# Attention: requests for inputs ahead of the store, five buffers, new orders on the engines, keys' stacking issued by ScalarE's queue

### Which function is being tuned?

```python
def _L0_xattn_ref(queries, keys, values, Wq, bq, Wk, bk, Wv, bv, Wo, bo):
    q = (queries @ Wq + bq).reshape(N, L, H, D)      # H = 16 heads, D = 8
    k = (keys @ Wk + bk).reshape(N, S, H, D)
    v = (values @ Wv + bv).reshape(N, S, H, D)
    sm = jnp.einsum('nlhd,nshd->nlhs', q, k) / math.sqrt(D)
    sm = jax.nn.softmax(sm, axis=1)
    attn = jnp.einsum('nlhs,nshd->nlhd', sm, v).reshape(N, L, H * D)
    return attn @ Wo + bo

x = x + jnp.tanh(g_xattn[0]) * _L0_xattn_ref(_layernorm(x, axis=-1), ctx_1024, ctx_1024, ...)
x = x + jnp.tanh(g_ffn[0]) * _L0_ffn_ref(_layernorm(x, axis=-1), ...)
x = x + jnp.tanh(g_xattn[1]) * _L1_xattn_ref(_layernorm(x, axis=-1), ctx_1024, ctx_1024, ...)
x = x + jnp.tanh(g_ffn[1]) * _L1_ffn_ref(_layernorm(x, axis=-1), ...)
```

### What was edited?

It does seven things, all in the attention:

- SyncE's queue requests x, ctx and the raw expert weights before the store of the group's queries and keys, in the loop's order, where these requests followed the stacking.
- The three transfers that fill KS are issued by ScalarE's queue (stack_keys), at the end of step (i, 1), after ScalarE has waited for the store.
- x16 has five buffers instead of four, and x's halves are made one group earlier on ScalarE (x_high at t = 3 for i + 3).
- TensorE: v_proj, centre, k_proj and q_proj stand at other places within their steps.
- ScalarE: ctx's high half, the key's high half, V's evacuation, the splitting of weights and the root move to other steps or places.
- GpSimd: the halving runs one tile ahead and stands last; the low half of x stands first, of ctx at t = 0.
- VectorE: the sums run one tile later, right before the inverse; the key's low half goes before the query's.

```diff
--- before.py
+++ after.py
@@ -29,7 +29,7 @@
 WC0 = F0 + FC * D
 RC0 = WC0 + FC + 1
 KTOP = 2 * T
-ERING, ZRING, VRING, XRING = 4, 2, 3, 4
+ERING, ZRING, VRING, XRING = 4, 2, 3, 5
 HB = H // 2
 XC = D + E0
 OC = 128
@@ -187,21 +187,18 @@
                     for hh in range(HQ):
                         a = 32 * var_ + DH * hh
                         nc.sync.dma_start(QM[a:a + DH, p, :, hh, :], src[hh]).then_inc(stacked[p], 16)
-                for var_, half in enumerate((0, 0, 1)):
-                    src = scratch[p, 1, half].rearrange("(g r) t -> r g t", g=QG)
-                    nc.sync.dma_start(KS[32 * var_:32 * var_ + 32, p, :, :], src).then_inc(stacked[p], 16)
 
             for i in range(-4, G):
-                if has(i + 1):
-                    stack(i + 1)
+                if 0 <= i < len(chunks):
+                    need(sp, wf_lo, i - 1)
+                    nc.sync.dma_start(raw(i), ins["experts1"][:, chunks[i]]).then_inc(raw_loaded[i % 2], 16)
                 if 2 <= i + 3 < G:
                     load_x(i + 3)
                     load_ctx(i + 3)
+                if has(i + 1):
+                    stack(i + 1)
                 if i == 0:
                     nc.sync.dma_start(X[:], ins["xT"][:, OWN * TG:T]).then_inc(own_loaded, 16)
-                if 0 <= i < len(chunks):
-                    need(sp, wf_lo, i - 1)
-                    nc.sync.dma_start(raw(i), ins["experts1"][:, chunks[i]]).then_inc(raw_loaded[i % 2], 16)
                 if 0 <= i - FIRST < 3:
                     sp.wait_ge(wf_lo, len(chunks))
                     nc.sync.dma_start(WR[:, i - FIRST], ins["experts0"][i - FIRST]).then_inc(w_loaded[i - FIRST], 16)
@@ -323,22 +320,22 @@
                               (OH[:, j % 2], OL[:, j % 2])).then_inc(own_done, 1)
 
             def body(i, t, n):
-                if t == 2 and has(i + 2):
-                    q_proj(i + 2)
+                if t == 3 and has(i + 2):
+                    v_proj(i + 2)
                 if tile(n + 1):
                     score(n + 1)
                 if t == 1 and has(i + 2):
                     variance(i + 2)
-                if t == 3 and has(i + 2):
-                    v_proj(i + 2)
+                if t == 0 and has(i + 2):
+                    centre(i + 2)
+                if t == 2 and has(i + 2):
+                    k_proj(i + 2)
+                if t == 2 and has(i + 2):
+                    q_proj(i + 2)
                 if tile(n - 4):
                     x1(n - 4)
                 if tile(n - 3):
                     pv(n - 3)
-                if t == 0 and has(i + 2):
-                    centre(i + 2)
-                if t == 2 and has(i + 2):
-                    k_proj(i + 2)
                 if tile(n + 1):
                     shift(n + 1)
                 if t == 0 and OWN <= i - 2 < G:
@@ -392,6 +389,14 @@
                                          BK[rows].rearrange("p (b h d) -> p b h d", b=NBG, d=DH), ACT.Copy,
                                          scale=1.0 / WSCALE).then_inc(v_out, 1)
 
+            def stack_keys(j):
+                p = j % 2
+                act.wait_ge(qk_stored, 32 * j + 32)
+                need(act, scored, TPG * (j - 1))
+                for var_, half in enumerate((0, 0, 1)):
+                    src = scratch[p, 1, half].rearrange("(g r) t -> r g t", g=QG)
+                    nc.scalar.dma_start(KS[32 * var_:32 * var_ + 32, p, :, :], src).then_inc(stacked[p], 16)
+
             def exps(n):
                 s = S[n % 2].rearrange("p u (h l) -> p (u h) l", l=L)
                 act.wait_ge(shifted, n + 1)
@@ -409,36 +414,38 @@
                 nc.scalar.activation(OH[:, j % 2, 128 * t:128 * t + 128], BO[n % 2], ACT.Copy).then_inc(o_hi, 1)
 
             def body(i, t, n):
-                if t == 0 and has(i + 2):
-                    x_high(i + 2)
+                if t == 1 and has(i + 2):
+                    square(i + 2)
                 if t == 3 and has(i + 2):
                     q_high(i + 2)
-                if t == 1 and has(i + 2):
-                    c_high(i + 2)
-                if t == 3 and has(i + 2):
-                    k_high(i + 2)
                 if tile(n - 4):
                     o_high(n - 4)
-                if t == 1 and has(i + 2):
-                    square(i + 2)
+                if t == 1 and has(i + 1):
+                    v_evac(i + 1)
                 k = i - 1
-                if t == 3 and 0 <= k < len(chunks):
+                if t == 0 and 0 <= k < len(chunks):
                     act.wait_ge(raw_loaded[k % 2], 16 * (k // 2 + 1))
                     nc.scalar.activation(WFH[:, chunks[k]], raw(k), ACT.Copy).then_inc(wf_hi, 1)
                 q = i - FIRST - 2
-                if t == 3 and 0 <= q < 2:
+                if t == 0 and 0 <= q < 2:
                     act.wait_ge(w_loaded[q], 16)
                     nc.scalar.activation(WH[:, q], WR[:, q, 0:WC0], ACT.Copy).then_inc(w_hi, 1)
-                if t == 2 and has(i + 1):
-                    v_evac(i + 1)
                 if tile(n - 5):
                     logits(n - 5)
                 if tile(n):
                     exps(n)
+                if t == 2 and has(i + 2):
+                    root(i + 2)
+                if t == 3 and has(i + 3):
+                    x_high(i + 3)
+                if t == 2 and has(i + 2):
+                    k_high(i + 2)
+                if t == 0 and has(i + 2):
+                    c_high(i + 2)
                 if t == 1 and has(i + 2):
                     logarithm(i + 2)
-                if t == 1 and has(i + 2):
-                    root(i + 2)
+                if t == 1 and has(i + 1):
+                    stack_keys(i + 1)
 
             nc.scalar.preload_act_table_set(TABLES)
             steps(body)
@@ -475,24 +482,24 @@
                                             [128, HB, 2, 2 * DH]), ALU.mult).then_inc(v_scaled, 1)
 
             def body(i, t, n):
-                if t == 2 and has(i + 2):
-                    c_low(i + 2)
+                if t == 2 and has(i + 3):
+                    x_low(i + 3)
                 k = i - 1
-                if t == 2 and 0 <= k < len(chunks):
+                if t == 1 and 0 <= k < len(chunks):
                     pool.wait_ge(wf_hi, k + 1)
                     nc.gpsimd.tensor_tensor(WFL[:, chunks[k]], raw(k), WFH[:, chunks[k]].bitcast(F32),
                                             ALU.subtract).then_inc(wf_lo, 1)
                 q = i - FIRST - 2
-                if t == 2 and 0 <= q < 2:
+                if t == 1 and 0 <= q < 2:
                     pool.wait_ge(w_hi, q + 1)
                     nc.gpsimd.tensor_tensor(WL[:, q], WR[:, q, 0:WC0], WH[:, q],
                                             ALU.subtract).then_inc(w_lo, 1)
-                if tile(n):
-                    halves(n)
-                if t == 3 and has(i + 3):
-                    x_low(i + 3)
                 if tile(n - 1):
                     scale_v(n - 1)
+                if t == 0 and has(i + 2):
+                    c_low(i + 2)
+                if tile(n + 1):
+                    halves(n + 1)
 
             steps(body)
 
@@ -552,21 +559,21 @@
 
             def body(i, t, n):
                 if t == 3 and has(i + 2):
-                    q_low(i + 2)
-                if t == 3 and has(i + 2):
                     k_low(i + 2)
                 if tile(n - 5):
                     see(n - 5)
+                if t == 3 and has(i + 2):
+                    q_low(i + 2)
+                if tile(n - 2):
+                    sums(n - 2)
+                if tile(n - 4):
+                    o_low(n - 4)
                 if tile(n - 2):
                     inverse(n - 2)
-                if tile(n - 4):
-                    o_low(n - 4)
+                if tile(n + 1):
+                    peaks(n + 1)
                 if t == 2 and has(i + 2):
                     q_scale(i + 2)
-                if tile(n + 1):
-                    peaks(n + 1)
-                if tile(n - 1):
-                    sums(n - 1)
                 if t == 1 and i == 1:
                     dve.wait_ge(own_loaded, 16)
                     nc.vector.tensor_scalar(X[:], X[:], W["bo"][:, 0:1], None, ALU.add).then_inc(own_biased, 1)
```

### What does the profiler show before the change?

The page is one execution under the profiler, slowest core; times in us unless marked ns, Lnnn a source line. Parts: engine busy times, 40 slices in busy tenths (PEclk is TensorE's granted clock), DMA queues, the critical chain, the costliest instruction groups (busy, mean ns, idle before and its releaser), DMA issues. The chain is left out here.

```text
span 573.8 us, 13587 instructions; the slowest of 8 cores (558.7 to 573.8 us)
## 1 busy us (share of the span) xinstructions
PE 440.2 (77%) x5193; PEld 253.6 (44%) x5193; DVE 412.6 (72%) x824; ACT 348.3 (61%) x631; POOL 325.6 (57%) x317
## 2 busy tenths in 40 slices
PE   1547888888888899697777889899656288589986
PEld 1223545555555555454433334434223146367763
DVE  5726767777777688577738989984996408658876
ACT  3236767777777677574338978989842236244453
POOL 2105567777777677566514756765772005359862
PEclk9978989999999899798868989999986678799999
DMA  4145435445554455532000111115221010089600
GB/s 106 35 131 181 121 110 160 135 145 160 159 155 134 135 163 156 165 96 58 2 23 0 38 37 38 39 37 171 88 73 39 1 20 1 9 187 230 171 18 19
DMA packets 40736, 53.72 MB, mean 94 GB/s; under 512 B 6320, under 2 KB 28704, under 8 KB 40672
## 3 DMA queue, kind: packets, MB, share of 16 engines
q1 hardware_dynamic: 40672, 52.86, 32.2%
HBM read 43.76 MB, written 9.08 MB: 92 GB/s over the span
## 5 line engine op out<-in xcount | busy, mean ns | idle before, releaser
L523 DVE TENSOR_REDUCE mx<-P 128x16 bf16<-128x1024 f32 x64 | 78.0, 1220 | 37.8 <-PE P L270 37.7
L462 POOL TENSOR_TENSOR zh<-ES 128x512 f32<-128x512 f32 x64 | 81.6, 1275 | 14.8 <-ACT ES L399 14.5
L858 POOL TENSOR_TENSOR HL<-HS,HH 128x1024 f16<-128x1024 f32 (+1 forms) x30 | 56.4, 1882 | 29.4 <-ACT HH L820 29.4
L399 ACT ACTIVATE ES<-P 128x1024 f32<-128x1024 f32 x64 | 65.5, 1023 | 4.6 <-PE P L280 4.5
L270 PE MATMUL P<-QM,KS 96*64 96x256 f16 x512 | 43.1, 294 | 26.0 <-DMA KS<-qk_scratch 25.9
L1483 POOL TENSOR_TENSOR f_ac<-f_au,CB 128x512 f32<-128x512 f32 x32 | 46.7, 1483 | 23.4 <-DMA CB<-c_dram 16.2
L471 POOL TENSOR_TENSOR VV<-v,rz 128x256 f32<-128x256 f32 x64 | 39.8, 622 | 22.9 <-DVE rz L535 18.7
L820 ACT ACTIVATE HH<-P,WR 128x512 f16<-128x512 f32 x72 | 52.2, 725 | 0.0
L819 ACT ACTIVATE HS<-P,WR 128x512 f32<-128x512 f32 x72 | 51.7, 719 | 0.5 <-PE P L725 0.5
L529 DVE TENSOR_REDUCE zz<-zh 128x16 f32<-128x512 f32 x64 | 43.3, 677 | 12.0 <-POOL zh L462 12.0
L270 PEld LDWEIGHTS P<-QM,KS 96*64 96x64 f16 x512 | 24.3, 114 | 56.0 <-DMA KS<-qk_scratch 33.3
(11 more groups left out here) (326 smaller groups left out, 1325.6 us busy)
## 6 DMA issues: line engine op xcount, KB each, us to landing
qk_scratch<-qk SPq DMA_DIRECT2D x32, 256.0 KB, 3.8
CB<-c_dram SPq DMA_DIRECT2D x32, 256.0 KB, 7.8
QM<-qk_scratch SPq DMA_DIRECT2D x192, 32.0 KB
KS<-qk_scratch SPq DMA_DIRECT2D x48, 128.0 KB
WR<-in_experts SPq DMA_DIRECT2D x9, 514.5 KB, 3.7
xg<-in_xT SPq DMA_DIRECT2D x16, 256.0 KB, 3.4
cg<-in_ctxT SPq DMA_DIRECT2D x16, 256.0 KB, 4.2
WR<-in_experts SPq DMA_DIRECT2D x8, 384.0 KB, 5.0
```

The source lines that it names most:

```text
L399: nc.scalar.activation(ES[:, n % ERING], s, ACT.Exp, scale=DH ** -0.5 / WSCALE ** 2).then_inc(exped, 1)
L462: nc.gpsimd.tensor_tensor(zh[:, n % ZRING], e[:, :, 0:L // 2], e[:, :, L // 2:L], ALU.add).then_inc(halved, 1)
L523: nc.vector.tensor_reduce(mx[:, n % 2], S[n % 2].rearrange("p u (h l) -> p (u h) l", l=L), AX.X, ALU.max).then_inc(maxed, 1)
L858: nc.gpsimd.tensor_tensor(HL[:, n % 2, hs], HS[:, n % 2, hs], HH[:, n % 2, hs], ALU.subtract).then_inc(low_back, 1)
```

### What were the times without the change?

| | |
|---|---|
| median of 3 runs | 575.88 us (575.83 to 577.69) |
| the profiled execution, its own time | 575.37 us |
| its span on the slowest core (core 5) | 573.8 us |
| spans of the eight cores | 558.7 to 573.8 us |
| granted TensorE clock, mean of each core | 0.913 to 0.939 |
| busy: TensorE, VectorE, ScalarE, GpSimd | 77%, 72%, 61%, 57% |
| attention's scores (L270), first to last start | 39.0 to 277.6 us |
| SyncE's queue and others of its kind (q1) | 52.86 MB, 32.2% of 16 DMA engines |

### What happened to the run time?

The edit saved 2.8% of the run time.

| | before | after |
|---|---|---|
| median | 575.88 us | 563.44 us |
| ratio of after to before | | 0.972 (95% interval 0.967 to 0.977) |
| spans of cores 0, 2, 4, 6, mean of one run | 560.8 us | 549.2 us |
| spans of cores 1, 3, 5, 7, mean of one run | 570.8 us | 553.9 us |

The kernel is faster by 2.8%. Times after range from 557.47 to 574.91 us; the ratio leaves out disturbed runs and stands for some 560 us. The spans of after are those of a run of 558.36 us. The profiled execution took 568.72 us: its core 2 ran 567.0 us at a granted clock of 0.897, where core 2 takes 548.3 to 551.5 us in the three runs behind the ratio. The traces are therefore read on cores 0 and 5. Core 0 is 2 to 6 us longer there than in those three runs (547.6 to 550.9 us), and core 5 is 4 to 15 us shorter (550.5 to 561.7 us), so the other odd cores are given beside it where a reading rests on it.

A forecast was written before the change was run, and what follows sets the result against it. The prediction took SyncE's queue chain from keys to scores as the attention's bound: 25.9 us of KS waits less some 10 staying gives about 16, of which 9 to 10 us kept, new orders zero; 566 us, range 550 to 579.

The forecast's parts named there:

- the one term it was made of: Attention: KS requests leave SyncE's chain for ScalarE, removing about 16 us of score waits, of which 9 to 10 us kept.
- the term counted as zero: Attention, engines' new orders: same work with each dependency one place nearer or farther, counted as zero.
- The chain through the queue is what the slowest core waits for: Attention, SyncE's queue: store, twelve QM requests, three KS requests precede a group's first score; cycle 15.0 us.
- Of 25.9 us of waits some 10 at the start stay, so 16 go.: Attention, TensorE's scores waiting for KS: 25.9 us in all, some 10 us at the start stay, about 16 us go.
- The new orders I count as zero.: Attention, engines' orders: the same work, each dependency one place nearer or farther, so no effect on the time.
- The prediction's row for VectorE: Attention's slices: VectorE 7 to 8 tenths busy, then waiting for something else in its order, so not all gain is kept.
- Moving the three requests gives 9 to 10 us: Attention, KS requests on ScalarE: 9 to 10 us kept; ScalarE pays about 1.35 us per group, mostly in idle time.
- The rival named in the prediction: Attention: ScalarE's requests before its exponential, GpSimd's low x waiting; 1.3 us in 16 groups, about 588 us; slower 0.18.
- A quieter start for the store: Attention, SyncE's queue: input requests come a little earlier against the store, giving it a quieter start; no separate size.

### Why the time came near the prediction, and by another way

The main cause: the attention had two limits, and the time of the slowest core falls only when both are moved. The engines' orders limited all cores: with only the new orders on TensorE, VectorE, ScalarE and GpSimd the even cores fell from 562.7 to 547.3 us (means of four cores over all runs, here and below). On the odd cores the chain through SyncE's queue limited too: with those orders they stayed at 569.2 us (571.4 before), their scores waiting 19.1 to 25.3 us for the stacked keys (1.5 to 3.1 us on the even cores), and the kernel gained 0.5%. The odd cores' queue takes 5.45 us to issue the queries' twelve transfers and the even cores' 4.08; that this is why only the odd cores meet the second limit is argued, not shown. The keys' requests on ScalarE's queue move that second limit: together with the orders and nothing else they gave 1.6%, the odd cores falling to 559.7 us. It is not gone: with the whole change the scores of the odd cores still wait 8.0 to 16.5 us for stacked queries and keys, where it was 19.8 to 25.9. The requests ahead of the store and the fifth buffer for x brought it to the measured 2.8%.

- **Size and side.** 566 us was forecast in a range of 550 to 579, and 563.44 us was the median: faster, as said. That the size came so near is luck, since the one term it was made of gives a loss when it stands alone, and the term counted as zero was needed for any gain.
- **The chain through the queue is what the slowest core waits for.** Right for the odd cores. Their scores waited 19.8 to 25.9 us for the keys before. But only core 5 was read. On the even cores that wait was 5.5 to 9.2 us, so they had another limit.
- **Of 25.9 us of waits some 10 at the start stay, so 16 go.** The difference came out on core 5, where the waits for stacked operands fell by 15.7 us, but its parts did not. Of the 25.9 us 7.0 lay before 60 us, 10.4 from there to 220 and 8.5 after. All of the wait for keys went, and 10.2 us of waits for the queries' twelve transfers, 6.0 of them from 60 to 220 us, came in its place.
- **"The new orders I count as zero."** This is the step that failed. Alone they are worth 0.5%, because the odd cores hide them; on the even cores they are worth 15 us; and without them the rest of the change makes the kernel 3.6% slower instead of 2.8% faster. The idle time that they close was in the trace: on core 0 VectorE waited 16.1 us for scores, 13.3 us for GpSimd's halves and 6.5 us for ScalarE in 160 us, and with the orders alone 3.1, 4.4 and 0.2 us. The prediction's row for VectorE, read as 7 to 8 tenths busy, is mostly 7 in the attention's slices, with 8 in two of them, and 7 to 9 after the change. Which of the moved lines does this was not taken apart.
- **Moving the three requests gives 9 to 10 us, most of ScalarE's 1.35 us per group falling into idle time.** Wrong as a statement on the move: alone it cost 3.1%. In the old order, on core 5, ScalarE reached the requests 6.8 us after SyncE's first request for the queries in one cycle and 4.8 in the next, about where SyncE itself had issued them (6.7 and 5.5), and the 1.27 us that issuing took stood before work for which VectorE waits (17.1 us in 160, 5.7 before). In the changed kernel they are mostly issued 2 to 4 us after that first request on the odd cores, of the 5.4 us and more that the queries take. With the new orders too they cost something: the even cores take 547.3 us with the orders alone and 558.8 with the keys' move added, and their scores wait 8.9 to 11.1 us for the keys instead of 1.5 to 3.1, as ScalarE issues them no sooner there than SyncE did. The rival named in the prediction, ScalarE's requests showing per group (588 us), is near what the move alone gave, 593 us. With the requests for inputs ahead of the store too, and the old orders, it was 595 us; there SyncE's queue also waited 40.0 us in 160 for GpSimd's splitting of weights.
- **A quieter start for the store.** Not seen. On core 5 the queue waits 49.7 us for the landing of 11 stores, where it was 42.3. What the earlier requests and the fifth buffer bring is 1.2% on top of the keys' move and the orders (ratio 0.972 against 0.984, intervals apart). The fifth buffer ends ScalarE's wait for it, 22.7 us in 160 with four buffers, though 16.4 us more of ScalarE's wait for TensorE's product with V stand in its place; what each of the two is worth by itself stays open, since with four buffers the ratio of 0.981 (0.975 to 0.986) overlaps with both neighbours.

The Trainium skill says, in "DMA: Bandwidth & Descriptors", section "Issuing engines are not separate DMA queues", that requests from several engines end on the same 16 DMA engines and that spreading them only saves the time of the sequencer that starts them. On what is saved the runs agree: the two queues together move the same 52.86 MB, and SyncE's is shorter by 1.35 us per group on an odd core. They add the price: ScalarE's order is longer by 1.27 us. That was a loss of 3.1% in ScalarE's old order, and in the new orders it took the ratio from 0.995 to 0.984.

### What carries over to other kernels?

Look at the spans of all cores before choosing the one trace to read. A steady gap between groups of cores that do the same work can mean, as here, that they stand against different limits, and then a change that moves only one limit shows little or harm in the slowest core. A transfer's request handed to a busy compute engine is an instruction in that engine's order. Ask when it will be reached, against when the old queue would have issued it, and who waits for the instruction behind it.

### What did the runs show of the hardware?

With the same program, the odd cores need 5.45 us to issue twelve QM requests and the even ones 4.08 us (454 against 340 ns for one). So it is on all eight cores in the kernel before and, on cores 0 and 5, in every kernel here; in some groups the issuing takes longer, up to 6.8 us on core 5 and 5.8 on core 0 in the kernel before. The two requests of the store take 0.89 us on both in the kernel before. The three KS requests take 1.35 and 1.26 us in most groups. Why the odd cores are slower at this was not tried. A queue that is just short enough on one core can thus be the limit on its neighbour.
